# A gated delta-rule layer on eight Trainium2 cores: sums of squares with 64 weight columns in both halves of the array and 4 moving columns, and the 64-token level spread over both halves

## The chip, the cores and the metric

One Trainium2 chip, all eight cores. Each core takes two of the sixteen sequences of the batch and computes them alone; nothing is exchanged. The metric is the device time of the slowest core in microseconds (us), as the median of several runs.

## What is computed

The input is 16 sequences of 256 tokens with 256 features. They are layer-normalized, and to the input are added a gated delta-rule attention with 16 heads of 128 key and 128 value features, and a feed-forward block with ternary weights. Of one head, cut to what the change touches:

```
q = l2norm(silu(conv(x @ Wq))) * DK**-0.5      # l2norm: x * rsqrt(sum(x*x) + 1e-6)
k = l2norm(silu(conv(x @ Wk)))
v = silu(conv(x @ Wv)); g = exp(-softplus(...) * exp(A_log)); beta = sigmoid(x @ Wb)
for t in tokens:                               # one state S of 128 x 128 a head
    S = S * g_t;  S = S + k_t (v_t - k_t S) beta_t;  o_t = q_t S
o = o * rsqrt(mean(o*o) + 1e-6) * norm_w * sigmoid(x @ Wga @ Wgb)
out = o @ Wo
```

The kernel solves the recurrence in chunks of 128 tokens. The products of keys with keys and with queries that a chunk needs, under the decay between the two tokens, are computed in levels: level h pairs, in each block of 2h tokens, the first h with the last h (h = 1, 2, 4, ... 64), and level 128 pairs the two chunks of a sequence. Both l2norm and the last norm need a sum of squares per token.

## The kernel before

A core has 512 tokens: NC = 4 chunks of P = 128 tokens, two chunks to each of NB = 2 sequences. H = 64 is half a chunk. Features lie on the partitions and tokens along the free axis, so that tokens become weight columns of a matmul and then rows of its output. Everything is 32-bit float.
The work of every engine is an order written out by hand. `pipeline` calls the function `step` of each engine once for each of the 16 heads, and one call is called a turn here. In turn i five heads are in flight: `a` (head i) has its levels computed, `b` (i-1) has its triangular system inverted and solved and its output computed, `c` (i+1) gets its projections, convolutions, first level and key norms, `d` (i-2) gets its output norm, and `e` (i+2) its gate projection. Engines wait for each other on semaphores only: `now` waits for a step of this head, `before` for the head before, `older` for two heads back. PE (TensorE) works through `step` of lines 537 to 596: five rounds of inverse product `inv_m`, `level`, `inv_t` with projections between them, then `inv_m64`, `level64`, `inv_t64`, `level128`, `solve_0`, `v_turn`, `diagonal(c)`, `solve_x`, `level(c, 1)`, `solve_1`, `proj_g(e)`, `output(b)`, `key_norms(c)`.

Three steps are changed:

- `key_norms` (L378 to L383) is the last step of a turn on PE. Its matmul at L382 has the squared keys of a chunk, `ksq`, as 128 weight columns and 64 columns of ones as moving operand, so that the sum for each token comes out 64 times over. On DVE (VectorE) `norms` (L1082) reads one column of each (L1086, L1087), and makes `b2n` (L1094) of it; `masks_0` (L1113, the tile AQc) follows it. The second level of the next turn on PE waits for AQc (the semaphore ev0). `gate_out` (L1173) stands ahead of `norms` on DVE and waits for the square of the output, `osq` (L888 on ACT, which is ScalarE).
- `out_norms` (L524 to L529) is the same for the outputs, with L528. It stands between level 2 and `inv_t` 2 of a turn. DVE adds a constant (L1178), POOL (GpSimd) takes the power (L1460), and PE spreads the result over the partitions two rounds later (`spread`, L535).
- `level64` (L423 to L429), the matmul at L427: for each chunk 64 weight columns of `KL` and 128 moving columns of `KQ` (keys and queries), output always on rows 0 to 63 of bank bB. POOL and DVE make the operands of level 128 after it (`up(a, 64)`, L1429 and L1107). DVE multiplies the key half of bB by `b2n` into LT64 (`masks64`, L1134), and ACT copies the query half into AQ (`level64` at L844, the copy at L848), which ACT does ahead of `queries` (L859) and of `solve` for the head before (`solve(b, .., 0)`, L875, the tile U). `solve_x` on PE (L494) waits for that U.

The last head has no successors; its turn and the tail behind the pipeline are filled with products of finished heads with Wo (`outputs`, L682).

The steps that are spread over both halves already are made with `chunk_halves()` (L297): for each chunk the 64 tokens of either half, with the output rows 0 to 63 or 64 to 127. `level` (L419), `diagonal` (L389), `inv_m` (L444) and `inv_t` (L460) are such steps.

Of the kernel before, what the change touches and what calls it, by code (L numbers as in the profile page):

```python
# [10 lines left out]
ALU = mybir.AluOpType  # L11
ACT = mybir.ActivationFunctionType
AX = mybir.AxisListType

P = 128
NB = 2
T = 256
TOK = NB * T
NC = TOK // P
# [4 lines left out]
ET = EXP // P  # L24
HALF = TOK // 2
FFN_STEPS = 2 * ET
SB = 32
H = P // 2
TAPS = 4
# [15 lines left out]
K_SM = K_ID64 + H  # L45
K_OSC = K_SM + NLEV * SB
K_HALF = K_OSC + H
K_NHALF = K_HALF + NC
K_ONES = K_NHALF + NC
# [21 lines left out]
def constants():  # L71
# [5 lines left out]
    for n, h in enumerate(LEVELS):  # L77
        for j in range(SB):
            t = (j // h) * 2 * h + h + j % h
            c[:, K_SM + SB * n + j] = (i % H // (2 * h) == t // (2 * h)) & (i % (2 * h) < h)  # L80
    c[:, K_OSC:K_OSC + H] = 1.0 / P
# [6 lines left out]
def build(nc, x_d, wh_d, wgb_d, sm_d, wfg_d, wb_d, wo_d, nw_d, wup_d, wgt_d, wdn_d, const_d, out_d):  # L88

    ctx = ExitStack()  # L90
    with ctx:
        def sb(name, shape, dt=F32):

            return ctx.enter_context(nc.sbuf_tensor(name, shape, dt))

        def bank(name):

            return ctx.enter_context(nc.psum_tensor(name, [P, 512], F32))
# [63 lines left out]
        ksq = sb("ksq", [P, TOK])  # L162
# [3 lines left out]
        b2n = sb("b2n", [P, NC])  # L166
        nh = sb("nh", [P, NC])
        mb = sb("mb", [P, NLEV, NC, SB])

# [3 lines left out]
        LT64 = [sb(f"LT64_{p}", [P, NC, 64]) for p in range(2)]  # L173
        AQ = [sb(f"AQ{p}", [P, NC, P]) for p in range(2)]
# [13 lines left out]
        osq = sb("osq", [P, TOK])  # L188
# [3 lines left out]
        bX, bY, bG, bA, bB, bT, bS, bM = [bank(f"bank{i}") for i in range(8)]  # L192
# [6 lines left out]
        S = {}  # L199
# [60 lines left out]
        def now(eng, u, *names):  # L260

            for n in names:
                eng.wait_ge(S[n], value(n, u.n))
# [7 lines left out]
        def older(eng, u, *names):  # L271

            for n in names:
                if u.n > 1:
                    eng.wait_ge(S[n], value(n, u.n - 2))

        def pipeline(step):

            u = [Unit(h) for h in range(HEADS)]  # L280
            for i in range(HEADS):
                step(u[i], u[i - 1] if i else None, u[i + 1] if i + 1 < HEADS else None,
                     u[i - 2] if i > 1 else None, u[i + 2] if i + 2 < HEADS else None, i % 2)
            return u[HEADS - 1], u[HEADS - 2]
# [5 lines left out]
        def halves(ap, h):  # L290

            d = " ".join(f"a{i}" for i in range(len(ap.shape) - 1))
            return ap.rearrange(f"{d} (n two h) -> {d} n two h", two=2, h=h)

        def chunk_halves():

            return [(c, c * P + s * H, slice(s * H, (s + 1) * H)) for c in range(NC) for s in range(2)]  # L297

        def conv_bank(u, i):

            return bfirst_v if u.h == 0 and i == 2 else bconv[i]
# [5 lines left out]
        def const(c0, n):  # L307

            return cst[:, c0:c0 + n]
# [37 lines left out]
        def _(pe):  # L347
            mm = nc.tensor.matmul
# [28 lines left out]
            def key_norms(u):  # L377

                now(pe, u, "ksq_ok")  # L380
                for c in range(NC):
                    last = mm(bY[:, (NC + c) * H:(NC + c + 1) * H], ksq[:, c * P:(c + 1) * P], const(K_ONES, H), start=True, stop=True)  # L382
                last.then_inc(S["ssk_mm"], 1)  # L383

            def diagonal(u):
# [37 lines left out]
            def level64(u):  # L423

                now(pe, u, "kq64", "kl64", "ev16")
                for c in range(NC):
                    last = mm(bB[0:64, c * P:(c + 1) * P].rearrange("p (k h) -> p k h", k=2),  # L427
                              KL[:, c * P:c * P + 64], KQ[:, :, c * P + 64:(c + 1) * P], start=True, stop=True)
                last.then_inc(S["lv64_mm"], 1)  # L429

# [93 lines left out]
            def out_norms(u):  # L524

                now(pe, u, "os_ok", "og_raw")
                for c in range(NC):
                    last = mm(bS[:, c * H:(c + 1) * H], osq[:, c * P:(c + 1) * P], const(K_OSC, H), start=True, stop=True)  # L528
                last.then_inc(S["st_mm"], 1)  # L529

            def spread(u):
# [7 lines left out]
            def step(a, b, c, d, e, p):  # L539
# [12 lines left out]
                for h in LEVELS[1:]:  # L552
                    if b:
                        inv_m(b, 1 - p, h)
                    if h == 2:
                        dense(fill[h][0])
                        level_outputs(a.h, "before lv2")
                    level(a, h)
                    if d and h == 2:
                        out_norms(d)  # L560
                    if h > 2:
                        dense(fill[h][0])
                    if d and h == 4:
                        spread(d)
                    spare(a.h, h)
                    level_outputs(a.h, f"m{h}")
                    if b:
                        inv_t(b, h)
                    dense(fill[h][1])
                    level_outputs(a.h, f"t{h}")  # L570
                if b:
                    inv_m64(b, 1 - p)
                if a:
                    level64(a)
# [25 lines left out]
                if c:  # L600
                    key_norms(c)
# [36 lines left out]
            def first_products(gu, first):  # L638

                diagonal(first)  # L640
                now(pe, gu, "ga_ok", "beta_exp")
                key_norms(first)

            def expert(k):

                e, half = divmod(k, 2)
                if k in (0, FFN_STEPS // 2):
                    pe.wait_ge(S["ternary_ok"], 2 if k else 1)
# [14 lines left out]
            def down(columns):  # L663

                pe.wait_ge(S["ffn_u"], FFN_STEPS)
                pe.wait_ge(S["hid_lo"], columns.stop)
# [62 lines left out]
            b, d = pipeline(step)  # L729

            gate2(b, None)
            for h in LEVELS[1:]:
                inv_m(b, 1, h)
                if h == 2:
                    out_norms(d)
                if h == 4:
                    spread(d)
                outputs(INVERSE_OUTPUTS, f"m{h}")
                inv_t(b, h)
                outputs(INVERSE_OUTPUTS, f"t{h}")  # L740
# [9 lines left out]
            output(b, 1)  # L750
            outputs(INVERSE_OUTPUTS, "o")
            out_norms(b)
            outputs(INVERSE_OUTPUTS, "st")
            spread(b)
# [4 lines left out]
        def _(act):  # L759
            A = nc.scalar.activation  # L760

            def tap(u, n):

                i, c0 = {"k": (0, C_K), "q": (1, C_Q), "v": (2, C_V)}[n]
                now(act, u, "sm_ok", f"proj_{n}")
                before(act, u, f"silu_{n}")
                A(acc[:, i, :], conv_bank(u, i)[:, :], ACT.Copy, scale=sm[:, c0 + 3:c0 + 4]).then_inc(S[f"tap_{n}"], 1)  # L767
# [76 lines left out]
            def level64(u, p):  # L844

                now(act, u, "k64_ok")
                older(act, u, "o_mm")
                A(AQ[p][0:64, :, 64:128],  # L848
                  bB[0:64, :].rearrange("p (c k s) -> p c k s", c=NC, k=2)[:, :, 1, :], ACT.Copy)\
                    .then_inc(S["q64_ok"], 1)  # L850

            def queries(u, p):

# [42 lines left out]
            def step(a, b, c, d, e, p):  # L896
# [47 lines left out]
                if b:  # L944
                    inv_t64(b)
                level64(a, p)
                queries(a, p)
                spare(a.h, 64)
# [84 lines left out]
            b, d = pipeline(step)  # L1033
# [11 lines left out]
        def _(ve):  # L1045
            TT2 = nc.vector.tensor_tensor
# [3 lines left out]
            def conv(u, n, j):  # L1050

                i, c0 = {"k": (0, C_K), "q": (1, C_Q), "v": (2, C_V)}[n]
                now(ve, u, f"tap_{n}" if j == 1 else f"cv{j - 1}_{n}")
                a = acc[:, i, :].rearrange("p (b t) -> p b t", b=NB)[:, :, j:T]
                s = conv_bank(u, i)[:, :].rearrange("p (b t) -> p b t", b=NB)[:, :, 0:T - j]
                STT(a, s, sm[:, c0 + 3 - j:c0 + 4 - j], a, ALU.mult, ALU.add).then_inc(S[f"cv{j}_{n}"], 1)  # L1056
# [59 lines left out]
            def masks(u, p, h):  # L1116
# [3 lines left out]
                if h > 1:  # L1120
# [3 lines left out]
                    mb[:, n, :, :].rearrange("p c (n h) -> p c n h", h=h), ALU.mult)  # L1124
                m = const(K_SM + SB * n, SB).bitcast(U32).rearrange("p (n h) -> p n h", h=h)\
                    .unsqueeze(1).to_broadcast([P, NC, SB // h, h])
                nc.vector.copy_predicated(halves(AQc[:, :, :], h)[:, :, :, 1, :], m, src[:, :, 1, :, :])\
                    .then_inc(S[f"ev{h}"], 1)

            def masks64(u, p):  # L1130

                now(ve, u, "lv64_mm", "b2_ok")
                older(ve, u, "m64_mm")
                TT2(LT64[p][0:64, :, :], bB[0:64, :].rearrange("p (c k s) -> p c k s", c=NC, k=2)[:, :, 0, :],  # L1134
                    b2n[0:64, :].unsqueeze(2).to_broadcast([64, NC, 64]), ALU.mult).then_inc(S["k64_ok"], 1)

            def inv_first(u, p):

# [233 lines left out]
            for t in (Tx, AQ[0], AQ[1]):  # L1372
                last = nc.vector.memset(t[:], 0.0)
# [10 lines left out]
            b, d = pipeline(step)  # L1384
# [209 lines left out]
```

## Time and profile before

| | |
|---|---|
| device time, median of 3 runs | 580.08 us (579.84 to 580.08) |
| span of the profiled execution, slowest core (0) | 579.7 us |
| spans of the eight cores | 577.1 to 579.7 us |
| mean granted TensorE clock, by core | 0.976 to 0.985 |
| PE busy with matmuls | 523.8 us, 90% |
| DVE, ACT, POOL busy | 439.4, 341.8, 320.8 us (76, 59, 55%) |
| chain that ended last: PE, DVE, issue | 53, 24, 16% |
| out_norms L528, level64 L427, key_norms L382: PE busy in all | 17.7, 17.4, 16.6 us |

The span runs from the first instruction of the profiled execution to its last, on the slowest core. Of that execution nothing but the span is on record as its own time; it lies 0.4 us under the median of the runs. Times on PE are best read as the distance between the starts of two groups, since matmuls overlap and their ends are modelled. In the steady part a turn is 29.5 us long on the mean (353.5 us from L494 of turn 1 to L494 of turn 13).

### The profile page before, as it was taken

The page shows a single profiled execution, that of the slowest core. Times are in us where ns is not written, and L with a number is a line of the kernel's source. Part 1 is how long each engine was busy: PE and PEld are TensorE (multiplying, and loading weights), DVE is VectorE, ACT ScalarE, POOL GpSimd, SP SyncE. Part 2 cuts the span into 40 slices and gives each one's busy share as a digit, 9 for nine tenths or more (in the row PEclk, how much of TensorE's full clock was granted, in tenths as well). Part 3 has the DMA queues.
Part 4 walks back from the last instruction along what each step waited for, and adds up shares of the span by engine and source line. Part 5 has one row for each costly group of instructions (what it writes and reads, how often), then busy time and mean ns, then how long its engine had stood idle before and what let it go on. Part 6 is the DMA issues. An engine that isn't in the chain of part 4 may idle for free.

```text
span 579.7 us, 17022 instructions; the slowest of 8 cores (577.1 to 579.7 us)
## 1 busy us (share of the span) xinstructions
PE 523.8 (90%) x6482; PEld 417.4 (72%) x6482; DVE 439.4 (76%) x949; ACT 341.8 (59%) x688; POOL 320.8 (55%) x438
## 2 busy tenths in 40 slices
PE   2778769999999999999989999999899999999996
PEld 1467658687877777777777777777777777877774
DVE  5997697979797979787878787888888888743212
ACT  3545474767675757575757676767666766614220
POOL 2058484666565757575757575757575757352101
PEclk9977798999999999999999999999999999999999
DMA  8710000100000000101010101010101000000001
GB/s 252 258 38 2 0 33 1 27 13 18 22 10 31 7 33 7 33 8 34 6 34 6 34 6 34 6 34 7 33 6 34 7 2 3 7 1 7 1 1 38
DMA packets 6416, 16.48 MB, mean 28 GB/s; under 512 B 960, under 2 KB 3136, under 8 KB 5824
## 3 DMA queue, kind: packets, MB, share of 16 engines
q1 hardware_dynamic: 6336, 15.39, 8.5%
q8 instruction: 53, 0.87, 0.6%
q14 instruction: 27, 0.22, 0.1%
HBM read 14.86 MB, written 0.52 MB: 27 GB/s over the span
## 4 chain that ended last, share of the span: by engine, by line
PE 53%; DVE 24%; issue 16%; DMA 2%; ACT 2%; POOL 1%; DVEq 1%; SPq 1%; POOLq 0%; ACTq 0%
PE bank L419 8%; DVE kq L1069 5%; PE bank L444 5%; PE bank L460 5%; PE bank L353 5%; DVE acc L1056 4%; PE bank L435 3%; DVE KQ L1107 3%; PE bank L354 3%; PE bank L355 3%; PE bank L528 3%; PE bank L682 2%; PE bank L535 2%; DMA slots<-wgt_dram 2%; PE bank L510 2%
## 5 line engine op out<-in xcount | busy, mean ns | idle before, releaser
L1421 POOL TENSOR_TENSOR G<-G 128x256 f32<-128x256 f32 (+2 forms) x96 | 59.5, 620 | 104.6 <-PE bank L419 70.8
L1056 DVE SCALAR_TENSOR_TENSOR acc<-bank,sm,acc 128x510 f32<-128x510 f32 x144 | 106.5, 740 | 6.3 <-ACT acc L767 5.0
L1107 DVE TENSOR_TENSOR KQ<-KQ,G 128x512 f32<-128x512 f32 (+1 forms) x112 | 76.7, 684 | 11.1 <-PE bank L419 8.2
L1429 POOL TENSOR_TENSOR KL<-KL,G 128x256 f32<-128x256 f32 x96 | 74.2, 772 | 10.7 <-PE bank L427 10.7
L767 ACT ACTIVATE acc<-bank,sm 128x512 f32<-128x512 f32 x48 | 33.0, 687 | 62.0 <-issue 50.3
L1439 POOL TENSOR_TENSOR osq<-osq,qsq 128x512 f32<-128x512 f32 x16 | 20.4, 1273 | 85.7 <-ACT osq L888 85.7
L444 PEld LDWEIGHTS bank<-Tm,L 64*64 64x64 f32 x1280 | 44.0, 134 | 32.4 <-issue 31.4
L419 PE MATMUL bank<-KQ,KL 128*64 128x64 f32 x1280 | 55.7, 230 | 7.7 <-DVE AQc L1113 4.9
L460 PE MATMUL bank<-M,Tt 64*64 64x64 f32 x1152 | 60.0, 224 | 0.0
L419 PEld LDWEIGHTS bank<-KQ,KL 128*64 128x64 f32 x1280 | 45.0, 139 | 19.8 <-issue 15.8
L444 PE MATMUL bank<-Tm,L 64*64 64x64 f32 x1280 | 54.5, 224 | 1.4 <-DVE Tm L1152 0.3
L823 ACT ACTIVATE M<-bank 128x256 f32<-128x256 f32 x80 | 30.3, 379 | 42.6 <-PE bank L444 42.6
L460 PEld LDWEIGHTS bank<-M,Tt 64*64 64x64 f32 x1152 | 47.1, 134 | 9.1 <-issue 3.7
L1152 DVE TENSOR_TENSOR Tm<-bank,Tm 128x128 f32<-128x128 f32 (+1 forms) x80 | 22.9, 286 | 36.3 <-PE bank L460 31.8
L353 PE MATMUL bank<-xh,whi 128*128 128x512 f32 x96 | 47.9, 499 | 1.4 <-DVE acc L1056 1.0
L1466 POOL TENSOR_TENSOR wlo<-wraw,whi 128x896 fp32r<-128x896 f32 x16 | 39.9, 2496 | 5.8 <-ACT whi L894 5.8
L1452 POOL TENSOR_TENSOR mb<-cst,b2n 128x128 f32<-128x128 f32 x96 | 38.2, 418 | 6.3 <-DVE b2n L1094 6.2
L1069 DVE SCALAR_TENSOR_TENSOR kq<-th,acc 128x512 f32<-128x512 f32 x32 | 40.5, 1305 | 0.0
L354 PE MATMUL bank<-xl,whi 128*128 128x512 f32 x96 | 38.5, 401 | 0.0
L796 ACT ACTIVATE th<-acc 128x512 f32<-128x512 f32 x48 | 30.1, 627 | 13.8 <-DVE acc L1056 13.6
L355 PE MATMUL bank<-xh,wlo 128*128 128x512 f32 x96 | 38.1, 397 | 0.0
L682 PE MATMUL bank<-wo,OG 128*128 128x256 f32 x128 | 34.8, 395 | 0.8 <-DVE OG L1183 0.8
(158 smaller groups left out, 1280.7 us busy)
## 6 DMA issues: line engine op xcount, KB each, us to landing
wraw<-wh_dram SPq DMA_DIRECT2D x16, 448.0 KB, 3.2
wo<-wo_dram SPq DMA_DIRECT2D x1, 2048.0 KB, 20.2
slots<-wup_dram SPq DMA_DIRECT2D x1, 1024.0 KB, 9.8
slots<-wgt_dram SPq DMA_DIRECT2D x1, 1024.0 KB, 12.8
slots<-wdn_dram SPq DMA_DIRECT2D x1, 1024.0 KB, 14.9
wgb<-wgb_dram SPq DMA_DIRECT2D x16, 64.0 KB, 1.8
xt<-x_dram SPq DMA_DIRECT2D x1, 512.0 KB, 3.7
out_dram<-xt SPq DMA_DIRECT2D x2, 256.0 KB, 2.0
```

The source lines that it names most:

```text
L353: mm(bnk[:, :], whi[p][:, cols], hi, start=first, stop=False)
L354: mm(bnk[:, :], whi[p][:, cols], lo, start=False, stop=False)
L355: return mm(bnk[:, :], wlo[p][:, cols], hi, start=False, stop=last)
L419: last = mm(bnk[rows, c * H:(c + 1) * H].rearrange("p (k n h) -> p k n h", k=2, h=h), left[:, t0:t0 + H], right, start=True, stop=True)
L444: last = mm(bM[rows, c * H:(c + 1) * H], L[p][rows, LEVELS.index(h), c, :], Tm[rows, c, :], start=True, stop=True)
L460: last = mm(bT[rows, c * H:(c + 1) * H], Tt[rows, c, :], M[rows, c, :], start=True, stop=True)
L682: last = mm(out_cols(out_bank, c), OG[:, u.h, c * P:(c + 1) * P], wo[:, u.h, :], start=(u.h == 0 and c % 2 == 0), stop=(u.h == HEADS - 1 a ...
L1056: STT(a, s, sm[:, c0 + 3 - j:c0 + 4 - j], a, ALU.mult, ALU.add).then_inc(S[f"cv{j}_{n}"], 1)
L1069: STT(dst, th[:, i, :], 1.0, acc[:, i, :], ALU.add, ALU.mult).then_inc(S[f"silu_{n}"], 1)
L1107: TT2(o, o, g, ALU.mult).then_inc(S[f"kq{2 * h}"], 1)
L1421: GT(G[2 * h][:, :].unsqueeze(2), g2[:, :, 0, :], g2[:, :, 1, :], ALU.mult)
L1429: GT(o, s, g, ALU.mult).then_inc(S[f"kl{2 * h}"], 1)
```

## The change

`key_norms` and `out_norms` issue 8 matmuls in place of 4: the weights are the 64 tokens of half a chunk, the output goes to the rows of that half, and the moving operand has SUMS = 4 columns in place of 64. The readers read the column that they read before. `level64` writes the chunks 0 and 2 to rows 0 to 63 and the chunks 1 and 3 to rows 64 to 127 of bB. Because of that DVE and ACT read bB in two instructions each, one for each half of the rows, with 128 columns in each in place of one with 256; both still write partitions 0 to 63.

```diff
+SUMS = 4
...
+        def level64_part(f, k):
+
+            return bB[f * H:(f + 1) * H, :].rearrange("p (b f k s) -> p b f k s", b=NB, f=2, k=2)[:, :, f, k, :]
...
                 now(pe, u, "ksq_ok")
-                for c in range(NC):
-                    last = mm(bY[:, (NC + c) * H:(NC + c + 1) * H], ksq[:, c * P:(c + 1) * P], const(K_ONES, H), start=True, stop=True)
+                for c, t0, rows in chunk_halves():
+                    last = mm(bY[rows, (NC + c) * H:(NC + c) * H + SUMS], ksq[:, t0:t0 + H], const(K_ONES, SUMS), start=True, stop=True)
                 last.then_inc(S["ssk_mm"], 1)
...
                 now(pe, u, "kq64", "kl64", "ev16")
                 for c in range(NC):
-                    last = mm(bB[0:64, c * P:(c + 1) * P].rearrange("p (k h) -> p k h", k=2),
+                    rows = slice(c % 2 * H, (c % 2 + 1) * H)
+                    last = mm(bB[rows, c * P:(c + 1) * P].rearrange("p (k h) -> p k h", k=2),
                               KL[:, c * P:c * P + 64], KQ[:, :, c * P + 64:(c + 1) * P], start=True, stop=True)
...
                 now(pe, u, "os_ok", "og_raw")
-                for c in range(NC):
-                    last = mm(bS[:, c * H:(c + 1) * H], osq[:, c * P:(c + 1) * P], const(K_OSC, H), start=True, stop=True)
+                for c, t0, rows in chunk_halves():
+                    last = mm(bS[rows, c * H:c * H + SUMS], osq[:, t0:t0 + H], const(K_OSC, SUMS), start=True, stop=True)
                 last.then_inc(S["st_mm"], 1)
...
-                A(AQ[p][0:64, :, 64:128],
-                  bB[0:64, :].rearrange("p (c k s) -> p c k s", c=NC, k=2)[:, :, 1, :], ACT.Copy)\
-                    .then_inc(S["q64_ok"], 1)
+                for f in range(2):
+                    last = A(AQ[p][0:64, f::2, 64:128], level64_part(f, 1), ACT.Copy)
+                last.then_inc(S["q64_ok"], 1)
...
-                TT2(LT64[p][0:64, :, :], bB[0:64, :].rearrange("p (c k s) -> p c k s", c=NC, k=2)[:, :, 0, :],
-                    b2n[0:64, :].unsqueeze(2).to_broadcast([64, NC, 64]), ALU.mult).then_inc(S["k64_ok"], 1)
+                for f in range(2):
+                    last = TT2(LT64[p][0:64, f::2, :], level64_part(f, 0),
+                               b2n[0:64, f::2].unsqueeze(2).to_broadcast([64, NB, 64]), ALU.mult)
+                last.then_inc(S["k64_ok"], 1)
```

On PE, at the seam of two turns, the order before is the following (`output` at L510 to L512, then `key_norms`, `inv_m` 2, a projection, level 2, `out_norms`, `inv_t` 2):

```order
L512 MATMUL bank<-AQ,U 128x128
L382 MATMUL bank<-cst,ksq 128x64 x4
L444 MATMUL bank<-Tm,L 64x64 x8
L353 MATMUL bank<-xh,whi 128x512
L354 MATMUL bank<-xl,whi 128x512
L355 MATMUL bank<-xh,wlo 128x512
L419 MATMUL bank<-KQ,KL 64x64 x8
L528 MATMUL bank<-cst,osq 128x64 x4
L460 MATMUL bank<-M,Tt 64x64 x8
```

And with the change, whose line numbers are a few higher:

```order
L518 MATMUL bank<-AQ,U 128x128
L387 MATMUL bank<-cst,ksq 64x4 x8
L450 MATMUL bank<-Tm,L 64x64 x8
L358 MATMUL bank<-xh,whi 128x512
L359 MATMUL bank<-xl,whi 128x512
L360 MATMUL bank<-xh,wlo 128x512
L424 MATMUL bank<-KQ,KL 64x64 x8
L534 MATMUL bank<-cst,osq 64x4 x8
L466 MATMUL bank<-M,Tt 64x64 x8
```

No step has moved; the two steps of sums have become 8 matmuls each with 64 rows of output and 4 columns. On ACT, behind the copy of the level-64 queries, before:

```order
L841 ACTIVATE Tx<-bank 64x4x64
L848 ACTIVATE AQ<-bank 64x4x64
L859 ACTIVATE AQ<-AQc 64x4x64 x2
L875 ACTIVATE U<-bank,b_1 128x128 x2
L866 ACTIVATE AX<-bank 128x512
```

With the change:

```order
L847 ACTIVATE Tx<-bank 64x4x64
L855 ACTIVATE AQ<-bank 64x2x64 x2
L865 ACTIVATE AQ<-AQc 64x4x64 x2
L881 ACTIVATE U<-bank,b_1 128x128 x2
L872 ACTIVATE AX<-bank 128x512
```

One copy has become two of half the width, ahead of U; DVE's product into LT64 has become two in the same way.

## Rows read from the trace of the kernel before

**Rows 1.** The page: span, and granted clock in 40 slices of it.

```profile
span 579.7 us, 17022 instructions; the slowest of 8 cores (577.1 to 579.7 us)
...
PEclk9977798999999999999999999999999999999999
```

**Rows 2.** The chain that ended last, from 291 us on: start us, us, what.

```profile
291.57 0.35 DVE KQ L1107
...
300.09 0.15 DVE ssk L1086
...
302.43 1.04 PE bank L528 x8
...
321.26 0.35 DVE KQ L1107
```

**Rows 3.** Timeline of PE, the same turn: start us, us, line, operation, [idle before].

```profile
289.39 1.09 PE L427 MATMUL bank<-KQ,KL 128*64 128x128 f32 x8
290.41 0.68 PE L479 MATMUL bank<-Tt,M 64*64 64x64 f32 x8
291.97 1.13 PE L435 MATMUL bank<-KQ,KL 128*128 128x256 f32 x4 [0.89 <-DVE KQ L1107]
292.93 0.61 PE L487 MATMUL bank<-Vn,Tx 128*128 128x128 f32 x4
293.38 0.60 PE L400 MATMUL bank<-cst,vv 128*128 128x128 f32 x4
293.91 0.69 PE L389 MATMUL bank<-kq 128*64 128x64 f32 x16
294.52 0.71 PE L494 MATMUL bank<-U,AX 128*128 128x128 f32 x4
...
298.65 1.00 PE L382 MATMUL bank<-cst,ksq 128*128 128x64 f32 x8
299.59 0.68 PE L444 MATMUL bank<-Tm,L 64*64 64x64 f32 x16
...
301.74 0.69 PE L419 MATMUL bank<-KQ,KL 128*64 128x64 f32 x16 [0.57 <-DVE AQc L1113]
302.36 1.10 PE L528 MATMUL bank<-cst,osq 128*128 128x64 f32 x8
```

**Rows 4.** Groups of instructions by line and form, PE: one narrow group.

```profile
L622 PE MATMUL bank<-wb,xn 128*128 128x16 f32 x16 | 1.9, 257 | 0.0
```

**Rows 5.** Timeline of DVE, the same turn.

```profile
291.83 0.41 DVE L1134 TENSOR_TENSOR LT<-bank,b2n 64x256 f32<-64x256 f32 x1
...
303.50 0.16 DVE L1178 TENSOR_SCALAR st<-bank 128x4 f32<-128x4 f32 x1 [0.33 <-PE bank L528]
304.12 0.29 DVE L1152 TENSOR_TENSOR Tm<-bank,Tm 128x128 f32<-128x128 f32 x1 [0.46 <-PE bank L460]
```

**Rows 6.** Timeline of ACT, the same turn.

```profile
292.27 0.38 ACT L848 ACTIVATE AQ<-bank 64x256 f32<-64x256 f32 x1 [0.78 <-DVE LT L1134]
292.68 0.84 ACT L859 ACTIVATE AQ<-AQc 64x256 f32<-64x256 f32 x2
293.58 0.63 ACT L875 ACTIVATE U<-bank,b 128x128 f32<-128x128 f32 x2
294.10 0.60 ACT L866 ACTIVATE AX<-bank 128x512 f32<-128x512 f32 x1
```

**Rows 7.** Timeline of all engines, from the turn of head 14.

```profile
496.89 0.65 POOL L1429 TENSOR_TENSOR KL<-KL,G 128x128 f32<-128x128 f32 x1 [2.83 <-PE bank L427]
...
506.20 0.16 DVE L1086 TENSOR_SCALAR ssk<-bank 128x4 f32<-128x4 f32 x1 [0.38 <-PE bank L382]
```

**Rows 8.** Timeline of all engines, the end.

```profile
570.18 1.10 PE L528 MATMUL bank<-cst,osq 128*128 128x64 f32 x8 [1.16 <-POOL osq L1439]
...
571.12 1.08 PE L682 MATMUL bank<-wo,OG 128*128 128x256 f32 x4
571.32 0.16 DVE L1178 TENSOR_SCALAR st<-bank 128x4 f32<-128x4 f32 x1 [1.82 <-PE bank L528]
```

## The prediction

> **What bounds the kernel now.** I read the page first: a span of 579.7 us, and TensorE's granted clock at its upper level, 2.4 GHz, in every slice from the eighth on [rows 1]; the cold part is the beginning alone. The 8 cores differ by under 0.5%, so one core's trace speaks for all. Then the chain of waits over one turn [rows 2], and around its pieces the timelines of PE, DVE and ACT [rows 3, 5, 6]. A steady turn has three stretches. From 301.74 through the rounds of levels the chain is PE without a gap, and `out_norms` (L528) is a piece of 1.04 us in it [rows 2]. Then it is DVE, until KQ for level 128 is made at 291.57 + 0.35 (shown a turn earlier); PE has idled 0.89 for it [rows 2, 3]. Then it is PE again up to `output`, the square on ACT, `gate_out`, `norms` and AQc on DVE [rows 2], for which PE idles 0.57 ahead of level 2 [rows 3]. Of the three changed steps one is on the chain in steady turns, and two stand ahead of an idle gap of PE.
>
> **What a group costs.** The distances of starts on PE [rows 3] give the price list, in passes (two to a matmul):
> - 16 passes with 64 weight columns, halves in turn, 64 moving columns: 293.91 to 294.52, 0.61 us, or 38 ns a pass (L389; L419 takes 0.62).
> - 8 passes with 64 weight columns, always the same half, 128 moving columns (L427): 289.39 to 290.41, 1.02, or 128 ns a pass.
> - 8 passes with 128 weight columns and 64 moving (L382): 298.65 to 299.59, 0.94, or 117 ns.
> - A group pays for standing beside one of another shape (weight rows * columns in the row): L487 before a group of its own shape takes 0.45, L400, with as many passes, before a 128*64 group 0.53: 0.08 at the end. L528 behind a 128*64 group takes 1.04 [rows 2], L382 behind its own shape 0.94: 0.10 at the start.
> - With 16 moving columns and 128 weight columns a pass takes (1.9 - 0.26) / 15 = 0.11 us [rows 4], as L382's with 64: the weight columns, not the moving ones, set the pace there. So I price 16 passes with 4 moving columns like L389's, at 0.61, and count nothing for the narrower moving side.
>
> **`out_norms`.** Before 1.04, after 0.61: 0.43. It now has the shape of the level before it, so the 0.08 at the end of L419 goes, and I take half of the 0.10 at the start: 0.05. Together 0.55 to 0.56, taken as 0.55. Ends: 0.43 (no gain by the shape) and 0.63 (the group at 0.54, if its narrow moving side shortens the last passes). Is all of it on the path? Behind it come DVE's L1178 and L1152, which idle 0.33 and 0.46 before them, both for PE [rows 5]; 0.79 covers 0.55, and 0.24 are left. What is late next there would be DVE. The inverse, levels and projections behind it move as one. Turns 2 to 14 have this pattern: 13 x 0.55 = 7.15. In turn 15 the group stands before L682, whose shape costs at the end: 0.45. In the tail the group waits for POOL's osq and 8 passes at 0.94 (570.18 to 571.12) become 0.61 [rows 8]: 0.33 for head 14; for head 15 DVE's read starts 1.14 after the first pass [rows 8], and that becomes some 0.8: 0.35. Sum 8.3.
>
> **`key_norms`.** Before 0.94; after 0.61, and 0.08 more behind L512 of another shape: 0.25 less. In a steady turn it buys nothing. DVE reads the sums at 300.09, behind `gate_out`, when PE had finished them at 299.59 [rows 2, 3]; and PE's own gain turns into a longer wait before level 2, 0.82 in place of 0.57. If the cover were gone (`gate_out` later than norms) it would be 0.25 a turn. It counts where DVE does wait for it: at the end of turn 14, DVE idles 0.38 for L382 [rows 7], and the end of turn 0, which looks the same. 2 x 0.25 = 0.5. The first use, at the start, I leave out.
>
> **`level64`.** Before 1.02. The halves in turn let one half load while the other runs: L389's two passes of one half with 64 columns are 2 x 38 = 77 ns apart, L427's, with 128 moving, 128 ns; 8 passes, 4 in each half, are then 4 x 0.128 = 0.51 plus the end charge, 0.6: 0.42 less. In steady turns PE then waits longer for KQ, 1.3 in place of 0.89 [rows 3]: nothing. In turns 14 and 15 there are no projections left for DVE, and POOL's KL for level 128 waits for L427 [rows 7]: 2 x 0.42 = 0.85.
>
> **The two new instructions.** DVE's L1134 takes 0.41 for 256 columns [rows 5] and has PE's level 128 behind it, so its own time is free; two halves end between 0 and 0.41 later. I take 0.1: L1178 takes 0.16 for 4 columns [rows 5], so about 0.1 of an instruction does not shrink with its width. ACT's copy holds ACT from 292.27 to 292.68, 0.41; two calls of 128 columns on U hold it 0.52 [rows 6]: 0.11 more, at most 0.41. Queued behind are AQ's other copies and U. U ends at 293.58 + 0.63 = 294.21, L494 starts at 294.52 [rows 3, 6]: 0.31, less a handover of 0.03 (L1134 to L848, [rows 5, 6]). Late by 0.1 + 0.11 = 0.21, inside 0.28: nothing.
>
> **Sum.** 8.3 + 0.5 + 0.85 = 9.65 us off a span of 579.7. The median of the runs, 580.08, lies 0.4 above that span, and I put the difference on it: 570.4.
>
> **A rule that speaks against it.** L389 shows the two column halves served side by side, 77 ns for a pair against 128 ns for one pass of L427 in one half. The Trainium skill, "TensorE: Matmul & The Clock Gate", Part 3, "The mechanism", says that a weight load overlaps running matmuls only where the row group differs; here both halves use all 128 rows. By that rule the new passes would follow one another, which is the first rival below. The trace speaks against it in this case.
>
> **The rivals.**
> - *Halves one after another.* Each pass then costs its load, half of L382's 117 ns: 16 x 0.058 = 0.94. `out_norms` gains only its place beside a like shape, 0.15, and `level64` nothing: 15 x 0.15 = 2, so 578. Against: L389. Chance 0.05.
> - *ACT gets late.* If the new calls each cost what the whole ones did, DVE is 0.41 and ACT 0.41 later, 0.82 against a cover of 0.28; 0.54 late at L494 in 12 turns is 6.5: 577. Values between give 571 to 577. For: the cover is thin. Against: U's two calls. Chance 0.10.
> - *DVE takes over.* The 0.24 left at L1152 is less than what DVE loses elsewhere, or POOL's chain through L1460 is late for the spread, and half of the steady gain is lost: 574. For: DVE is the bound for a third of the turn. Against: it idles behind PE in this stretch. Chance 0.11.
> - *Slower: a pass with few moving columns has a price of its own.* The change doubles the passes. If one of 64 weight columns and 4 moving costs the 0.11 of rows 4, 16 cost 1.76: `out_norms` is 0.72 - 0.13 = 0.59 longer, and `key_norms` 0.82 + 0.08, of which PE's idle 0.57 hides all but 0.33. 13 x 0.92 = 12, 592. It decides from 1.17 / 16 = 73 ns a pass for `out_norms` alone. Against: rows 4 has 128 weight columns. Chance 0.04.
>
> **The numbers.** My forecast has 0.70. Its own range is 568.6 (0.08 more in 13 turns and in the rest, by the upper end of `out_norms` and somewhat more) to 572 (13 x 0.12 less, by the lower). To hold the time 8 times in 10 the range takes in most of "DVE takes over" and the milder half of "ACT gets late": 568.5 to 575. A measurement here can tell some 0.2%, 1.2 us, from no change. Faster by more than that are the forecast and the first three rivals but for a rest of 0.02: 0.93. Within 0.2%: 0.02. Slower: 0.05, with 0.01 for causes not named.
>
> **What would show it.** In the profile after, L534 (the new `out_norms`) should stand x16 with some 0.6 from its start to the next group's, and L387 as well; the idle before level 2 should be about 0.8 and that before level 128 1.3; L494 should still start right behind `diagonal`. A steady turn, 29.7 from KQ to KQ in rows 2 (291.57 to 321.26), should be 0.55 shorter. The forecast is wrong if the 16 passes take over 0.9, if L494 shows a wait for U in steady turns, or if DVE's idle before L1152 is gone while the turn is not shorter.

## The result, and the profile after

The changed kernel takes 582.63 us (median of 20 runs, 579.97 to 594.12) against 580.03 us before (20 runs, 579.44 to 581.93). The ratio is 1.0039, with a 95% interval of 1.0026 to 1.0052: 0.4% slower, where 1.7% faster was forecast. Runs in which all cores of a die ran longer at a lower clock are left out of the ratio, here and below, and of the ranges below.

The profiled execution took 582.76 us. The head of its page (slowest core, 0; 40 slices):

```profile
span 581.0 us, 17566 instructions; the slowest of 8 cores (573.9 to 581.0 us)
...
PEclk9987889999999999999989898999999989999997
```

The span is 1.3 us longer than in [rows 1], while PE is busy for less (518.1 us). What is new is in the row of the clock: an 8 in slices 21, 23, 25 and 33 and a 7 in the last, where [rows 1] has 9. The cores, which were within 2.6 us of each other, have come apart (span and mean granted clock; cores 2 to 6 lie between):

```profile
core 0: 581.0 us, clock 0.956
core 1: 580.2 us, clock 0.959
...
core 7: 573.9 us, clock 0.970
```

All clocks are lower than the 0.976 to 0.985 of before. The time goes by the slowest core of a run; in this one the fastest took 573.9 and the slowest 581.0. Core 0's turns, cut at the first pass of `solve_x` (L500), show where it went (length, busy time of PE, PEld, DVE, ACT, POOL, granted clock, DMA):

```profile
176.65:205.49 28.84, 26.95 (x402) 21.12 (x400) 24.50 (x56) 20.08 (x42) 18.98 (x27) 1.00 0.07 20
205.49:234.35 28.86, 26.96 (x402) 21.13 (x400) 24.57 (x56) 20.03 (x42) 19.04 (x27) 1.00 0.07 20
234.35:264.69 30.34, 28.45 (x401) 22.41 (x399) 24.50 (x56) 20.53 (x43) 19.52 (x28) 0.94 0.06 20
264.69:295.15 30.46, 28.56 (x403) 22.37 (x400) 24.50 (x56) 20.31 (x43) 19.18 (x27) 0.94 0.06 19
```

Two kinds of turn: 28.85 us at a clock of 1.00, and 30.4 us at 0.94. The first kind is what was forecast: before, a turn is 29.46 us on the mean (353.5 / 12), so it is 0.6 shorter. The second kind is 1.5 us longer than the first and 1 us longer than a turn before. Core 0 has 6 of the second kind among its 12 steady turns, core 1 has 8, core 7 has 3, and the kernel before has none on any core. The time line of PE in one of them:

```profile
288.35 0.66 PE L433 MATMUL bank<-KQ,KL 128*64 128x128 f32 x8
289.05 0.65 PE L485 MATMUL bank<-Tt,M 64*64 64x64 f32 x8
290.93 1.96 PE L441 MATMUL bank<-KQ,KL 128*128 128x256 f32 x4 [1.24 <-DVE KQ L1113]
292.69 1.06 PE L493 MATMUL bank<-Vn,Tx 128*128 128x128 f32 x4
293.54 1.06 PE L405 MATMUL bank<-cst,vv 128*128 128x128 f32 x4
294.54 0.69 PE L394 MATMUL bank<-kq 128*64 128x64 f32 x16
```

and the same stretch with its two neighbours, as the clock was granted:

```profile
287.70:291.10 3.40, 2.12 (x26) 1.66 (x26) 3.39 (x7) 2.27 (x5) 2.30 (x2) 1.00 0.24 70
291.10:294.50 3.40, 3.40 (x12) 2.75 (x12) 1.51 (x2) 2.08 (x7) 1.38 (x1) 0.50 0.19 70
294.50:297.90 3.40, 3.39 (x45) 2.62 (x44) 1.93 (x4) 2.17 (x8) 1.03 (x2) 1.00 0.00 0
```

The clock is at 2.4 GHz (1.00) until 291.1 and at 1.2 GHz (0.50) for the next 3.4 us, then up again. It falls as level 128 (L441) begins. In the stretch ahead of it PE was busy for 2.12 of 3.4 us: the shortened 64-token level took 0.70 in place of 1.02, and the wait for KQ was 1.24 in place of 0.89 [rows 3]. The kernel before has in the same stretch:

```profile
288.60:292.00 3.40, 2.51 (x26) 1.96 (x25) 3.40 (x7) 2.27 (x5) 2.09 (x2) 1.00 0.22 67
292.00:295.40 3.40, 3.40 (x40) 2.94 (x41) 1.59 (x3) 3.03 (x10) 2.08 (x2) 1.00 0.19 72
```

2.51 of 3.4 us busy, and the clock stays at 1.00 behind it. That is not yet the whole of it: a turn of the changed kernel that keeps its clock has the same 2.12 us and the same wait.

```profile
228.51:231.91 3.40, 2.12 (x26) 1.66 (x26) 3.39 (x7) 2.27 (x5) 2.29 (x2) 1.00 0.24 49
231.91:235.31 3.40, 3.40 (x42) 2.90 (x44) 1.72 (x3) 3.02 (x10) 2.21 (x2) 1.00 0.22 91
```

So the thin stretch is in every steady turn, and the clock falls behind it in some. What runs at the lower level in the cold turn above is level 128, `solve_0` and `v_turn` (L441, L493, L405): 3.6 us from start to start of `diagonal` (290.93 to 294.54) in place of 1.94 [rows 3]. In all 40 such turns of the eight cores the clock fell 25.9 to 27.1 us after `solve_x`, that is from 0.3 us before the start of level 128 to 0.7 behind it. On core 0 four cold turns follow each other, with the fall at 26.0, 26.4, 26.7 and 27.0 us, and the next turn is spared; the other cores show the same drift, each at other turns. So which turns are caught goes with the moment at which level 128 comes, and not with another load of TensorE. No run tests what sets that moment.

A turn of the same core at the upper clock, to be laid beside [rows 3]:

```profile
229.16 0.66 PE L433 MATMUL bank<-KQ,KL 128*64 128x128 f32 x8
229.86 0.65 PE L485 MATMUL bank<-Tt,M 64*64 64x64 f32 x8
231.74 1.13 PE L441 MATMUL bank<-KQ,KL 128*128 128x256 f32 x4 [1.24 <-DVE KQ L1113]
...
233.68 0.69 PE L394 MATMUL bank<-kq 128*64 128x64 f32 x16
234.35 0.71 PE L500 MATMUL bank<-U,AX 128*128 128x128 f32 x4
...
238.57 0.63 PE L387 MATMUL bank<-cst,ksq 128*64 128x4 f32 x16
239.30 0.68 PE L450 MATMUL bank<-Tm,L 64*64 64x64 f32 x16
...
241.31 0.69 PE L424 MATMUL bank<-KQ,KL 128*64 128x64 f32 x16 [0.42 <-DVE AQc L1119]
241.81 0.61 PE L534 MATMUL bank<-cst,osq 128*64 128x4 f32 x16
242.35 0.68 PE L466 MATMUL bank<-M,Tt 64*64 64x64 f32 x16
```

`out_norms` (L534) is 0.54 from its start to the next group's, from 1.03; `key_norms` (L387) 0.73, from 0.94; `level64` (L433) 0.70, from 1.02. Part of the 0.73 is a wait that the time line does not mark, 0.10 us from the end of the last pass of L387 to the start of L450. `inv_m` needs Tm from DVE:

```profile
238.70 0.45 DVE L1153 STREAM_TRANSPOSE Tm<-Tt 128x256 f32<-128x256 f32 x1
```

Tm is ready at 239.15, and L450 starts 0.15 behind it in every steady turn on core 0 (0.26 before the change, when PE was the later of the two). The group behind `level64` is held in the same way: `inv_t64` (L485) starts 0.10 behind the end of ACT's copy of M (L841) in all these turns, from 0.42 before the change. Ahead of `solve_x`, `diagonal` (L394) now takes 0.67 in place of 0.61. The likely reason is on DVE and ACT; in the turn before this one:

```profile
202.75 0.58 DVE L1141 TENSOR_TENSOR LT<-bank,b2n 64x128 f32<-64x128 f32 x2
```

```profile
203.36 0.56 ACT L855 ACTIVATE AQ<-bank 64x128 f32<-64x128 f32 x2 [1.21 <-DVE LT L1141]
...
204.81 0.62 ACT L881 ACTIVATE U<-bank,b 128x128 f32<-128x128 f32 x2
```

The two products end 0.58 after the first starts, from 0.41, and the two copies hold ACT for 0.58 (to 203.94), from 0.41 [rows 5, 6]: 0.34 late together. U ends at 205.43 and `solve_x` starts at 205.49; the 0.31 that lay between [rows 3, 6] has gone, and PE waits 0.05 us a turn.

Core 0's budget: up to the first `solve_x` of the steady part 0.6 less; its 12 steady turns 12 x 0.6 less for the change and 6 x 1.5 more for the clock, 2.0 more; turns 13 to 15 89.95 in place of 92.33, 2.4 less; the end 18.16 in place of 15.93, 2.2 more. The end has a cold stretch of its own; core 0, then core 1, whose end stayed at the upper clock:

```profile
569.19 0.63 PE L534 MATMUL bank<-cst,osq 128*64 128x4 f32 x16 [1.16 <-POOL osq L1447]
...
571.18 2.08 PE L541 MATMUL bank<-cst,rr 128*128 128x128 f32 x8 [0.30 <-POOL rr L1468]
574.04 3.78 PE L688 MATMUL bank<-wo,OG 128*128 128x256 f32 x8 [0.78 <-DVE OG L1191]
```

```profile
573.05 1.16 PE L541 MATMUL bank<-cst,rr 128*128 128x128 f32 x8 [0.30 <-POOL rr L1468]
574.99 1.99 PE L688 MATMUL bank<-wo,OG 128*128 128x256 f32 x8 [0.78 <-DVE OG L1191]
```

The spread (L541) takes 2.08 us on core 0 and 1.16 on core 1, and the last products with Wo run at half speed. PE had idled 1.16 us for the squares of the last head just before, on both cores. Cores 0, 3 and 6 end in 18.2 us from the last `solve_x` on, the five others in 15.5 to 15.7; before, all eight took 15.9 to 16.1.

### The profile page after: what moved, and what is told of

Read it like the earlier page. It is cut to its first block, busy times and chain, and to the rows that moved or that the text cites. A ratio compares the mean times of both kernels' runs of the same rounds, so it can differ in the third digit from the quotient of the medians.

```text
span 581.0 us, 17566 instructions; the slowest of 8 cores (573.9 to 581.0 us)
## 1 busy us (share of the span) xinstructions
PE 518.1 (89%) x6738; PEld 407.5 (70%) x6738; DVE 440.1 (76%) x965; ACT 343.9 (59%) x704; POOL 325.8 (56%) x438
## 4 chain that ended last, share of the span: by engine, by line
PE 55%; DVE 22%; issue 16%; DMA 3%; ACT 2%; POOL 1%; SPq 1%; DVEq 1%; POOLq 0%; ACTq 0%
PE bank L424 8%; PE bank L450 5%; PE bank L466 5%; PE bank L358 5%; DVE kq L1075 5%; PE bank L441 4%; DVE acc L1062 3%; PE bank L359 3%; PE bank L360 3%; PE bank L688 3%; DMA slots<-wdn_dram 3%; DVE KQ L1113 3%; PE bank L541 3%; PE bank L516 2%; PE bank L394 2%
## 5 line engine op out<-in xcount | busy, mean ns | idle before, releaser
L1429 POOL TENSOR_TENSOR G<-G 128x256 f32<-128x256 f32 (+2 forms) x96 | 65.3, 681 | 99.2 <-PE bank L424 61.7
L450 PEld LDWEIGHTS bank<-Tm,L 64*64 64x64 f32 x1280 | 44.3, 134 | 33.0 <-issue 32.3
L450 PE MATMUL bank<-Tm,L 64*64 64x64 f32 x1280 | 54.5, 224 | 2.3
L441 PE MATMUL bank<-KQ,KL 128*128 128x256 f32 x64 | 22.6, 486 | 18.3 <-DVE KQ L1113 17.9
```

The source lines that it names most:

```text
L441: last = mm(bA[:, b * T:(b + 1) * T].rearrange("p (k h) -> p k h", k=2), KL[:, b * T:b * T + P], KQ[:, :, b * T + P:(b + 1) * T], start=Tr ...
L450: last = mm(bM[rows, c * H:(c + 1) * H], L[p][rows, LEVELS.index(h), c, :], Tm[rows, c, :], start=True, stop=True)
L1429: GT(G[2 * h][:, :].unsqueeze(2), g2[:, :, 0, :], g2[:, :, 1, :], ALU.mult)
```

## The experiments

**Theory A:** the shorter `level64` leaves TensorE too little work in the stretch ahead of level 128, and the clock then falls to 1.2 GHz for 3.4 us, in which the widest matmuls of the turn run. **Theory B:** the sums with 4 moving columns are the thin work that pulls the clock down. **Theory C:** the two reads on DVE and ACT make PE late, and the clock is beside the point. The first four ran on one chip beside the kernel before (580.13 us), the last four on another (580.00 us).

**Sums alone.** The two steps of sums as changed, the 64-token level and its reads on ACT and DVE as before (the cut is against the changed kernel, and DVE's product is taken back in the same way):

```diff
-                    rows = slice(c % 2 * H, (c % 2 + 1) * H)
-                    last = mm(bB[rows, c * P:(c + 1) * P].rearrange("p (k h) -> p k h", k=2),
+                    last = mm(bB[0:64, c * P:(c + 1) * P].rearrange("p (k h) -> p k h", k=2),
...
-                for f in range(2):
-                    last = A(AQ[p][0:64, f::2, 64:128], level64_part(f, 1), ACT.Copy)
+                A(AQ[p][0:64, :, 64:128],
+                  bB[0:64, :].rearrange("p (c k s) -> p c k s", c=NC, k=2)[:, :, 1, :], ACT.Copy)\
...
```

> Both steps of sums as in the change (64 weight columns, both halves, 4 moving columns), the 64-token level and its two reads as in the kernel before. Theory A (the shorter 64-token level leaves TensorE too little work ahead of level 128, and its clock then falls to 1.2 GHz for 3.4 us, 1.5 us longer a turn): no steady turn at the lower clock, steady turns of 28.85 us, 570 to 572 us, ratio 0.983 to 0.986. Theory B (the sums with 4 moving columns are too little work and pull the clock down): still 3 to 8 turns a core at the lower clock, 579 to 585 us. Theory C (the two reads on DVE and ACT are late): no cold turns matter, 571 us.

Measured: 570.16 us (569.64 to 572.5), ratio 0.9834 (0.9812 to 0.9856). A stretch of 28.8 us, about a steady turn, of the slowest core, 7:

```profile
200.00:228.80 28.80, 27.28 (x400) 21.56 (x400) 24.33 (x55) 19.92 (x41) 18.63 (x26) 1.00 0.07 22
```

No steady turn of any core was cold, and the spans lay between 565.2 and 567.9 us. B is out for the steady turns: the thin sums are all in this kernel.

**The 64-token level alone.** The other half of the change; the sums as before. The cut is against the changed kernel and shows `out_norms`; `key_norms` is taken back likewise:

```diff
-                for c, t0, rows in chunk_halves():
-                    last = mm(bS[rows, c * H:c * H + SUMS], osq[:, t0:t0 + H], const(K_OSC, SUMS), start=True, stop=True)
+                for c in range(NC):
+                    last = mm(bS[:, c * H:(c + 1) * H], osq[:, c * P:(c + 1) * P], const(K_OSC, H), start=True, stop=True)
```

> Only the 64-token level over both halves, with its two reads each on DVE and ACT; the sums as in the kernel before. Theory A: cold stretches of 3.4 us that begin near the start of level 128 in 3 to 10 steady turns a core, 583 to 592 us, slower than before. Theory B: no cold steady turn, 579.2 us (0.85 less, for turns 14 and 15). Theory C: steady turns longer than 29.45 us without a lower clock.

Measured: 592.1 us (587.62 to 593.23), ratio 1.0181 (1.0145 to 1.0216). Its slowest core, 6, had 7 cold steady turns, the others 3 to 6; two cold ones and one that was not:

```profile
178.47:209.45 30.98, 29.20 (x385) 23.15 (x383) 24.59 (x56) 21.20 (x46) 19.98 (x28) 0.95 0.07 19
209.45:240.47 31.02, 29.34 (x386) 23.28 (x384) 24.64 (x56) 19.94 (x42) 18.92 (x26) 0.94 0.06 19
331.98:361.41 29.43, 27.73 (x385) 21.94 (x383) 24.58 (x56) 20.06 (x42) 18.92 (x27) 1.00 0.07 20
```

31.0 against 29.43 us: 1.6 us each. C is out as the main cause, since the turns that are not cold are as long as before, with the reads in two parts. With one part the kernel is 1.8% slower, with the other 1.7% faster.

**The whole change with the idle time filled.** Two matmuls of a tile that is finished since the start (gaT), in each turn with heads b and c, between `inv_t64` and `level128`; nobody reads their output:

```diff
+            def filler(u, n):
+
+                for c in range(n):
+                    mm(bS[0:64, c * P:(c + 1) * P], gaT[:, c * P:c * P + 64], gaT[:, 0:P], start=True, stop=True)
...
+                if b and c:
+                    filler(a, 2)
                 if a:
                     level128(a)
```

> The whole change, and in each turn that has heads b and c two matmuls more on TensorE behind the second step of the 64-token inverse (64 weight columns, 128 moving, one half, 4 passes, some 0.5 us, into a bank that nobody reads there), inside the idle time before level 128. They are work beside the computation. Theory A: the clock stays at 2.4 GHz in the steady turns, 570 to 571.5 us, ratio 0.982 to 0.985, though the kernel does more work. Theory B: no better than the change, 579 to 585 us. Theory C: no better than the change.

Measured: 573.9 us (571.92 to 574.49), ratio 0.9881 (0.9861 to 0.9902). Core 0: a stretch of a turn's length, and the last 10 us:

```profile
202.30:231.10 28.80, 27.48 (x405) 21.53 (x403) 24.55 (x56) 19.98 (x42) 18.97 (x27) 1.00 0.07 20
...
559.80:570.00 10.20, 5.90 (x18) 3.98 (x16) 2.07 (x3) 0.00 (x0) 0.61 (x1) 0.55 0.14 51
```

The filling (L440), level 128 there, after an idle time of 0.66 us, and the 3.4 us ahead of it:

```profile
227.25 0.65 PE L440 MATMUL bank<-gaT 128*64 128x128 f32 x4
228.56 1.13 PE L446 MATMUL bank<-KQ,KL 128*128 128x256 f32 x4 [0.66 <-DVE KQ L1120]
...
225.19:228.59 3.40, 2.70 (x30) 1.94 (x29) 3.40 (x7) 2.27 (x5) 2.42 (x2) 1.00 0.25 60
```

The steady turns are as A has them: none cold on any core, 28.83 us, with more work on PE than the change has (2.70 of 3.4 us ahead of level 128, in place of 2.12) and with the shorter level and both of its split reads still in. The filling raises the busy share and shortens the idle time together, so these runs do not tell which of the two the clock answers to. It is 8.7 us faster than the change by doing more. The total missed what was expected by 2.4 us. The last stretch has it: a clock of 0.55. Four of the eight cores (0, 2, 4, 5) were at the lower clock at the end and took 17.8 to 17.9 us from the last `solve_x` on, the four others 15.5 to 15.7.

**The sums of the outputs alone.** The edit of `key_norms` and of the 64-token level taken back, that of `out_norms` kept.

> Only the sums of squares of the outputs changed; the sums of keys and the 64-token level as before. By the price list of the prediction 8.3 us less than before: 571.7 us, and at most 0.5 us more than with both sums changed, since the keys' step stands ahead of an idle gap. Theory B, if the outputs' sums are the thin work: cold turns here too, above 578 us.

Measured: 572.1 us (570.96 to 572.8), ratio 0.9851 (0.9831 to 0.9872). The edit of this one step brings 8.0 us, where 8.3 had been worked out. The 12 steady turns take 346.15 us with it alone and 346.08 with both sums (core 0), so the keys' sums buy nothing there, as forecast; turns 13 to 15 take 90.9 in place of 90.65. By the medians it is 1.9 us slower than with both sums, where at most 0.5 was expected; the intervals of the two overlap. In its profile core 6 has a cold end, 18.16 us, so a cold end comes without the shorter 64-token level too.

**The sums with 64 moving columns.** As the kernel with the sums alone, with

```diff
-SUMS = 4
+SUMS = 64
```

> As the kernel with both sums changed and the 64-token level as before, but with 64 moving columns in place of 4 in each of the 8 matmuls. The prediction counted nothing for the narrow moving side: then this takes within 1 us of the kernel with 4 columns, 570 to 571.5 us, and its 16 passes stand 0.61 us apart from the next group. If the narrow side is what made the sums short, steady turns are longer than 28.8 us. Theory B (few moving columns pull the clock down) has nothing more to gain here, since no steady turn was cold with 4.

Measured: 570.06 us (569.72 to 571.11), ratio 0.9825 (0.9807 to 0.9843), against 0.9834 with 4. In the profile `out_norms` is 0.59 us long in place of 0.54, and the 12 steady turns of core 0 take 346.5 us in place of 346.1. The narrow moving side is worth some 0.05 us a turn; the halves are worth the rest.

**The 64-token level over both halves for the last two heads only.**

```diff
-                    rows = slice(c % 2 * H, (c % 2 + 1) * H)
+                    rows = slice(c % 2 * H, (c % 2 + 1) * H) if u.h >= HEADS - 2 else slice(0, H)
...
+                if u.h >= HEADS - 2:
+                    for f in range(2):
+                        last = A(AQ[p][0:64, f::2, 64:128], level64_part(f, 1), ACT.Copy)
+                else:
+                    last = A(AQ[p][0:64, :, 64:128],
+                             bB[0:64, :].rearrange("p (c k s) -> p c k s", c=NC, k=2)[:, :, 1, :], ACT.Copy)
```

DVE's product is parted in the same way.

> Both sums changed; the 64-token level over both halves for the last two heads only, where the chain runs through it, and as before for the other 14. Theory A: no cold steady turn, and turns 13 to 15 0.4 us shorter than with the sums alone; 569.5 to 570.5 us. If the last two heads' shorter level also brings a lower clock, in the tail, the slowest core shows it with 2 us more.

Measured: 569.33 us (569.16 to 570.09), ratio 0.9812 (0.9795 to 0.9829). Turns 13 to 15 take 89.92 us, against 90.65 with the sums alone, so 0.7 less where 0.4 was expected; no steady turn is cold. It has the lowest median of all, and it does no work for the clock's sake. Whether it beats the sums alone (0.9834, interval up from 0.9812) is not settled by these runs; the turns of its profile say that it should, by 0.7 us.

**The same with the tail filled,** by two matmuls in the wait for the last squares:

```diff
             outputs(INVERSE_OUTPUTS, "o")
+            for _ in range(2):
+                mm(bB[:, 0:2 * P], gaT[:, 0:P], gaT[:, 0:2 * P], start=True, stop=True)
             out_norms(b)
```

> As the one before, and two matmuls (128 weight columns, 256 moving) on TensorE in the 1.16 us in which it waits for the last head's squares at the end. Theory: the lower clock that some cores show in the last 10 us has the same cause, too little work on TensorE just before; then no core is cold there until its work ends, the end segment is 15.5 us on all cores, and the median is 0 to 2 us under the kernel without. If the cause lies elsewhere, some cores still end in 17.8 us.

Measured: 570.69 us (568.97 to 572.61), ratio 0.9829 (0.9805 to 0.9854). Inconclusive: no core was cold at the end in its profile, but none was without the filling either, and the median is 1.4 us higher, not lower.

**The whole change, filled at both places.**

> The whole change with the two matmuls a turn of the filled kernel, and the same filling at the tail. The filled kernel took 573.9 us, with 4 of 8 cores cold in the last 10 us (17.8 in place of 15.6 us from the last solve_x). If that is what it lost against the kernel with the sums alone, this one takes 570 to 571.5 us. If not, it stays above 573.

Measured: 570.56 us (569.45 to 571.63), ratio 0.983 (0.981 to 0.985), against 0.9881 without the filling of the tail: the 3 us that had been missing, on another chip and each beside the kernel before. Of the cores of all its runs none took 570 us or more (32 spans, at most 569.8), where 18 of 40 did without the filling. Core 0 at the end, filled in the steady turns only:

```profile
558.47 0.64 PE L539 MATMUL bank<-cst,osq 128*64 128x4 f32 x16 [1.16 <-POOL osq L1454]
...
560.47 1.75 PE L546 MATMUL bank<-cst,rr 128*128 128x128 f32 x8 [0.30 <-POOL rr L1475]
563.00 3.78 PE L695 MATMUL bank<-wo,OG 128*128 128x256 f32 x8 [0.78 <-DVE OG L1198]
```

and with the tail filled too (L766 is the filling):

```profile
556.10 1.03 PE L766 MATMUL bank<-gaT 128*128 128x256 f32 x4
557.43 0.64 PE L539 MATMUL bank<-cst,osq 128*64 128x4 f32 x16 [0.30 <-POOL osq L1456]
...
559.43 1.16 PE L546 MATMUL bank<-cst,rr 128*128 128x128 f32 x8 [0.30 <-POOL rr L1477]
561.36 1.99 PE L695 MATMUL bank<-wo,OG 128*128 128x256 f32 x8 [0.78 <-DVE OG L1200]
```

The idle time before `out_norms` is 0.30 in place of 1.16, the spread (L546) takes 1.16 in place of 1.75, and the last products 1.99 in place of 3.78. All eight cores end in 15.5 to 15.6 us.

## Why the prediction was wrong

**The step that failed** is the one on `level64`: "In steady turns PE then waits longer for KQ, 1.3 in place of 0.89 [rows 3]: nothing." The wait came out at 1.24, and it was not nothing. A longer wait on an engine off the critical path costs no time by itself, but it took the busy time of PE ahead of level 128 from 2.51 to 2.12 of 3.4 us, and the clock fell there in 3 to 8 of 12 steady turns. The first part had read the clock as a fact of the kernel ("in every slice from the eighth on") and not as something that the change could move; no rival had it. Each fall costs 1.5 us, since the passes at half speed are on the chain. That it is `level64`: with it alone 592.1 us, without it 570.2, with it and two useless matmuls no cold steady turn.

**A second step** is the tail, where 0.33 and 0.35 us were to be gained and the clock was again taken as given. At the upper clock the end is 0.4 us shorter (15.50 on core 1, from 15.9); on cores 0, 3 and 6 it is 2.2 longer. The two together make up the miss: on core 0 six cold turns at 1.5 us and 2.7 at the end are some 12 us, and 582.6 lies 12.2 above the forecast. The metric takes the core that lost most: core 1 had more cold turns, eight, and core 0 was slowest by its end. Which edit makes the end cold is open: it was cold on 8 of the 48 cores of the six profiles with the short `out_norms` and no filling there, and on none of the 16 of the kernel before and the one with the 64-token level alone.

**The price list held, with one correction.** Medians of the starts on PE over turns at the upper clock, before and with the change: from level 2 to the group after `out_norms` 0.62 + 1.03, now 0.50 + 0.54: 0.61 less, where 0.55 to 0.56 was worked out (0.05 of the rest is the narrow moving side, which was counted at nothing). The 0.12 at the level ahead is the share of the shape. `key_norms` with the last step ahead of it (one pass of L512): 0.11 + 0.93, now 0.21 + 0.73, so 0.10 less and not 0.25. The price was right, the rest is the wait for Tm: in the turn of head 14, where Tm is early, the group takes 0.56 (505.73 to 506.29), behind a group of another shape as well. It is all given back in PE's wait for AQc, as said. That wait was forecast at 0.82 and is 0.42 [rows 3 have 0.57]. The forecast took it from a turn that is not typical: every fourth turn before is 0.25 us longer than the rest, and the turn of [rows 2, 3] is one of them; in the others the wait was 0.3. Nothing followed from it here, but the cover that had been counted on was half as thick as the row said. Turns 13 to 15: 1.0 for `out_norms`, 0.85, 0.25 and 0.33 for the group of head 14 make 2.43; 2.4 were seen, the sum by two misses that cancel: the sums of squares alone brought 1.7 for 1.58, the 64-token level 0.7 for 0.85.

**`level64` itself** was taken at 0.60. It took 0.70 in steady turns and 0.59 in the turn of the last head, and both times the next group was waiting for ACT's M; so 0.60 was not too low a price, but M was not looked at. Where it is on the chain it brought 0.7 us for the last two heads (90.65 to 89.92), with 0.85 forecast.

**The rivals.** *Halves one after another* did not happen: 16 passes in 0.54 us are 34 ns a pass. So the rule of the Trainium skill, "TensorE: Matmul & The Clock Gate", Part 3, "The mechanism", that a weight load overlaps running matmuls only where the row group differs, did not bind here, with 128 rows in both halves. *Slower: a pass with few moving columns has a price of its own*: no, by the same 34 ns; that the kernel came out slower has another cause. *DVE takes over*: no; 0.6 us a turn arrived in full. *ACT gets late*: in part. The delay was 0.34 us, not 0.21, because half of the width cost more than half of the time on both engines (0.29 on DVE, 0.27 on ACT, from 0.41 and 0.38). It ate the cover, and PE waits 0.05 us before `solve_x`. Over the turns that costs nothing: at the upper clock they take 28.84 us on the mean with the split reads and 28.84 with the sums alone (core 0).

**The forecast of 570.4 us** is met by the kernel without the edit that did the harm (570.16). That nearness is partly luck: the sum counted 0.85 for the 64-token level, which this kernel does not have, and 0.55 a turn for the sums, which brought 0.62. As a forecast of this change it was wrong in size and in sign.

## What to carry to other kernels

Work that is taken from TensorE off the critical path can cost time: look how busy it is in the stretches around its waits, and what runs right behind them, before counting a longer wait at nothing. Look, too, at what the next group on TensorE waits for: both `key_norms` and `level64` were shortened until a tile of DVE or ACT set the start of the group behind them. If the clock of a changed kernel is lower in the slices of the page, cut the trace at one point of each turn; two kinds of turn, alike but for the clock, tell apart what the change gives and what the clock takes. Parting 128 weight columns into the two column halves of the array paid here (1.03 to 0.54 us for the same sums), most beside a group of the same shape.

## What the runs showed of the hardware

- The granted clock fell to 1.2 GHz in a kernel whose TensorE was busy for 89% of the span, with no wait of it in a steady turn longer than 1.25 us. Which turns are caught differs from core to core (3 to 8 of 12), so the slowest of the eight stands far above their mean, 581.0 against 576.8 us, and the runs of one kernel spread over 5 us where they had spread over 2.5. The caught turns had the same 2.12 of 3.4 us and the same wait as the spared ones; they differ in the moment of the fall, which drifts through the turn by some 0.3 us from one cold turn to the next.
- A change of shape costs as it is entered: behind a 128*128 pass of L518 the first pass of L387 (128*64) came 0.10 us later than L382 (128*128) had. Inside, 16 passes of 128*64 took 0.54 us behind a group of their own shape and 0.56 behind another, where the next group did not wait.
- Reading half of the columns is far from half of the time: 0.29 against 0.41 us on DVE, 0.27 against 0.38 on ACT.
- Left open: why the runs of a kernel without cold steady turns still differ by up to 3 us (569.64 to 572.5). In the longer ones one or two cores stand out by some 3 us at a lower mean clock (570.7 us at 0.979, 570.3 at 0.975), which would fit a cold end, but the traces of these runs were not kept. In the profiles the cores differ most ahead of the first `solve_x` of the steady part.
